# Mask request on SyncE's queue, held-back loads, and paired score products in a four-layer graph kernel

### What is the reference?

```python
# 1: attention, 8 heads of 64
attn = softmax(where(m2, q @ k.T * 64**-0.5, -big)) * 0.33 + 0.33 * adj + 0.33 * exp(-dist)   # dist is adj
x = ln(x + (attn @ v) @ W_out + b_out)
# 2: hypergraph convolution twice, H = adj != 0
h = ln(relu(Dn * (H @ (Be * (H.T @ (x @ W1.T)))) + b1)) * gamma + beta
x = ln(x + Dn * (H @ (Be * (H.T @ (h @ W2.T)))) + b2)
# 3: attention by gates, three hops
e = leaky_relu(sj[None, :] + si[:, None] + ab, 0.2)          # sj, si = (x @ Wv + bv) @ aw
T = adj * exp(e); T = T / T.sum(-1)
x = ln(relu(x @ Wk[0] + T @ x @ Wk[1] + T @ T @ x @ Wk[2] + bk.sum(0)))
# 4: mean of the neighbours
x = ln(relu(concat([x, adj @ x / deg]) @ W3.T))
```

### What does the change do?

- SyncE's queue: the node mask is requested second, after `W_qkv` (before: fifth on ScalarE's queue). `W1` and all later loads of that queue wait until `W_qkv` has landed.
- TensorE's pass: `S_(s, 1)` directly follows `S_(s, 0)`, and both `hT_` transposes follow; before, they alternated. `AT_` moves ahead of `T3_(s-1, 0)`.
- The `bank_` table is dealt anew, and with it the waits that guard reused banks (`after(...)`).
- The heads (groups 0 and 1) and the passes of ScalarE, VectorE and GpSimd are put in a new order. No operation is added or removed.

The list of VectorE and GpSimd, and most of the heads, are left out here.

```diff
-        bank_qk = (1, 6, 4, 5)
+        bank_qk = (0, 2, 2, 0)
...
-        bank_AT = 0
+        bank_AT = 3
         bank_S = (1, 6)
-        bank_PT = (2, 0)
+        bank_PT = (3, 0)
...
+        bank_y0 = (3, 4)
+        bank_ax = (7, 3)
+        bank_h = (5, 7)
+        bank_hT = (3, 5)
+        bank_y1 = (1, 3)
+        bank_xT2 = 1
+        bank_Z01 = (7, 4)
+        bank_Z2 = (6, 1)
+        bank_si = (0, 7)
+        bank_T1 = (7, 4)
+        bank_T2 = (7, 7)
+        bank_xT3 = (4, 5)
+        bank_Z3 = (3, 0)
+        bank_T3 = (6, 6)
+        bank_hw = (0, 3)
...
         def _(sp):
             sp.dma_start(wqkv_raw[:].rearrange("p c h t d -> p c (h t d)"),
                          W_qkv.rearrange("(c p) n -> p c n", p=P)).then_inc(ld_wqkv, 16)
+            sp.dma_start(mask8[:], nodemask).then_inc(ld_mask, 16)
             sp.dma_start(adj_in[:], ag[:, 0:G, :]).then_inc(a_in, 16)
             sp.dma_start(mask_bc8[:], mask_rows[0:1, :].rearrange("a n -> (a n)").partition_broadcast(P)).then_inc(m_in, 16)
+            sp.wait_ge(ld_wqkv, 16)
             sp.dma_start(w1_raw[:], W1.rearrange("(c p) n -> p c n", p=P)).then_inc(ld_w1, 16)
             sp.dma_start(w2_raw[:], W2.rearrange("(c p) n -> p c n", p=P)).then_inc(ld_w2, 16)
             sp.dma_start(xin[:], xg[:, 0:G, :]).then_inc(x_in, 16)
@@ -680,27 +682,26 @@
                     h_(s - 1, 0)
                     h_(s - 1, 1)
...
                 if live(s, 1):
+                    after(pe, act_qk, 4, s, 3)
                     S_(s, 0)
+                    after(pe, dve_hb, 2, s - 1, 2)
+                    S_(s, 1)
                 if live(s - 1, 0):
                     hT_(s - 1, 0)
-                if live(s, 1):
-                    S_(s, 1)
-                if live(s - 1, 0):
                     hT_(s - 1, 1)
                     hw_(s - 1, 0)
                     hw_(s - 1, 1)
+                    after(pe, act_exp, 4, s, 1)
                     y1_(s - 1, 0)
                 if live(s, 1):
                     v_(s, 0)
                 if live(s - 1, 0):
                     y1_(s - 1, 1)
                 if live(s, 1):
-                    after(pe, dve_y1, 2, s - 1, 1)
                     v_(s, 1)
...
                 if live(s - 1, 0):
+                    after(pe, dve_z0, 2, s - 1, 1)
                     si_(s - 1, 1)
                 if live(s + 1, 2):
-                    after(pe, act_Z1, 2, s - 1, 1)
+                    after(pe, act_E, 4, s - 1, 2)
                     qk_(s + 1, 0)
                 if live(s - 1, 0):
                     T1_(s - 1, 0)
                 if live(s + 1, 2):
                     qk_(s + 1, 1)
                 if live(s - 1, 0):
+                    after(pe, dve_z0, 2, s - 1, 2)
                     T1_(s - 1, 1)
                 if live(s, 1):
+                    after(pe, act_qk, 4, s + 1, 1)
                     PT_(s, 1)
...
                     Z3_(s - 1, 1)
-                    after(pe, dve_y0, 2, s, 2)
+                if live(s, 1):
+                    after(pe, dve_zb, 2, s - 1, 1)
+                    AT_(s)
+                if live(s - 1, 0):
                     T3_(s - 1, 0)
-                if live(s, 1):
-                    AT_(s)
                 if live(s + 1, 1):
+                    after(pe, act_qk, 4, s + 1, 2)
                     qk_(s + 1, 2)
                 if live(s - 1, 0):
+                    after(pe, dve_o3, 2, s - 1, 1)
                     T3_(s - 1, 1)
...
             def head():
 
                 mask_column()
-                w1_transposes()
-                pe.wait_ge(set_lo, 2)
                 qk_(0, 0)
                 qk_(0, 1)
+                w1_transposes()
+                pe.wait_ge(act_qk, 1)
+                w2_transposes()
+                pe.wait_ge(act_qk, 2)
                 qk_(0, 2)
-                pe.wait_ge(set_hi, 4)
-                pe.wait_ge(set_lo, 4)
+                gamma_row()
+                qk_(0, 3)
+                S_(0, 0)
+                pe.wait_ge(set_lo, 6)
+                S_(0, 1)
+                beta_row()
                 v_(0, 0)
-                qk_(0, 3)
-                pe.wait_ge(set_hi, 6)
-                pe.wait_ge(set_lo, 6)
-                w2_transposes()
-                S_(0, 0)
+                pe.wait_ge(set_hi, 7)
                 pe.wait_ge(set_lo, 7)
-                S_(0, 1)
-                gamma_row()
                 v_(0, 1)
-                pe.wait_ge(act_exp, 1)
-                beta_row()
-                pe.wait_ge(act_exp, 4)
+                pe.wait_ge(act_exp, 3)
...
             for k in range(QB):
                 act.dma_start(xblk[k * Q:(k + 1) * Q], x_block(0, k)).then_inc(xb_in, 16)
-            act.dma_start(mask8[:], nodemask).then_inc(ld_mask, 16)
 
             copy = ACT.Copy
...
                 if live(s - 2, 0):
                     out_(s - 2, 0)
-                if live(s, 1):
+                    out_(s - 2, 1)
+                if live(s, 1):
+                    qk_(s, 2)
                     qk_(s, 3)
-                    mask_(s)
-                if live(s - 2, 0):
-                    out_(s - 2, 1)
                 if live(s - 1, 0):
                     relu_(s - 1, 0)
                     relu_(s - 1, 1)
+                if live(s, 1):
+                    gate_(s)
+                if live(s - 1, 0):
                     hT_(s - 1, 0)
                     hT_(s - 1, 1)
                 if live(s, 1):
                     exp_(s, 0)
                     exp_(s, 1)
-                if live(s - 1, 0):
+                    v_(s, 0)
+                if live(s - 1, 0):
+                    aT_(s - 1)
                     xT2_(s - 1)
...
```

More of the change, by code:

```diff
@@ L730, in group @@
                 if live(s - 1, 0):
+                    after(pe, dve_o2, 2, s - 1, 1)
                     T2_(s - 1, 1)
@@ L735, in group @@
                 if live(s - 1, 0):
+                    after(pe, dve_y0, 2, s, 1)
                     Z3_(s - 1, 0)
@@ L777, in head @@
                 column_sums()
+                pe.wait_ge(set_copy, 4)
                 PT_(0, 0)
-                pe.wait_ge(set_copy, 4)
+                pe.wait_ge(act_v, 1)
                 qk_(1, 0)
-                qk_(1, 1)
                 PV_(0, 0)
+                W_(0, 0)
                 pe.wait_ge(act_qk, 5)
                 PT_(0, 1)
-                W_(0, 0)
+                qk_(1, 1)
                 PV_(0, 1)
+                pe.wait_ge(dve_y0, 1)
+                AT_(0)
+                pe.wait_ge(set_wkc, 4)
@@ L787, in head @@
                 w3_transposes()
-                pe.wait_ge(dve_y0, 1)
+                W_(0, 1)
                 gate_sums()
-                W_(0, 1)
-                AT_(0)
-                pe.wait_ge(set_wjc, 1)
+                ax_(0, 0)
                 qk_(1, 2)
-                ax_(0, 0)
-                pe.wait_ge(set_lo, 12)
+                pe.wait_ge(set_lo, 13)
+                h_(0, 0)
+                ax_(0, 1)
+                h_(0, 1)
                 qk_(1, 3)
-                ax_(0, 1)
@@ L811, in head @@
                 PT_(1, 0)
+                pe.wait_ge(set_lo, 15)
                 Z_(0, 0)
+                pe.wait_ge(act_v, 3)
                 si_(0, 0)
@@ L815, in head @@
                 Z_(0, 1)
+                pe.wait_ge(act_v, 4)
+                PV_(1, 0)
+                si_(0, 1)
+                qk_(2, 0)
+                pe.wait_ge(act_E, 4)
                 T1_(0, 0)
[L817 to L820, removed]
+                qk_(2, 1)
+                T1_(0, 1)
                 pe.wait_ge(act_qk, 9)
                 PT_(1, 1)
-                T1_(0, 1)
-                qk_(2, 1)
                 T2_(0, 0)
+                W_(1, 0)
                 PV_(1, 1)
-                W_(1, 0)
-                pe.wait_ge(act_qk, 10)
+                pe.wait_ge(dve_Y, 2)
+                xT3_(0, 0)
                 T2_(0, 1)
-                xT3_(0, 0)
+                Z3_(0, 0)
+                xT3_(0, 1)
                 W_(1, 1)
-                xT3_(0, 1)
-                Z3_(0, 0)
+                T3_(0, 0)
                 AT_(1)
                 Z3_(0, 1)
-                T3_(0, 0)
+                ax_(1, 0)
                 qk_(2, 2)
+                pe.wait_ge(dve_o3, 1)
                 T3_(0, 1)
-                ax_(1, 0)
                 ax_(1, 1)
@@ L1072, in group @@
                     x2_(s - 1, 0)
-                    E_(s - 1, 0)
+                    Z1_(s - 1, 0)
+                if live(s, 1):
+                    v_(s, 1)
+                if live(s - 1, 0):
                     after(act, dve_sj, 2, s - 1, 2)
                     Z2_(s - 1, 1)
+                    E_(s - 1, 0)
+                    Z1_(s - 1, 1)
+                    E_(s - 1, 1)
+                    al_(s - 1, 0)
                     x2_(s - 1, 1)
-                    al_(s - 1, 0)
-                    E_(s - 1, 1)
-                    Z1_(s - 1, 1)
+                    al_(s - 1, 1)
```

(274 more changed lines are left out.)

176 lines of the change are left out of this document (59 added, 117 removed).

### What does the profiler show before the change?

The page is one execution under the profiler, slowest core; times in us unless marked ns, Lnnn a source line. Parts: engine busy times, 40 slices in busy tenths (PEclk is TensorE's granted clock), DMA queues, the critical chain, the costliest instruction groups (busy, mean ns, idle before and its releaser), DMA issues.

```text
span 1252.1 us, 32829 instructions
## 1 busy us (share of the span) xinstructions
PE 1214.1 (97%) x9397; PEld 1083.7 (87%) x9397; DVE 1095.7 (88%) x3452; ACT 956.0 (76%) x2783; POOL 487.9 (39%) x1138
## 2 busy tenths in 40 slices
PE   3999999999999999999999999999999999999995
PEld 3888899898889898889898989998889989888974
DVE  2889898999898989998989999899989899989885
ACT  3877877877877777877787887787787787787763
POOL 2633444333444333343433343423344433344432
PEclk9999999999999999999999999999999999999998
DMA  8201111011111111112011111101111101111000
GB/s 232 45 19 32 40 39 29 20 36 30 39 39 38 19 29 30 39 39 39 21 26 32 37 39 39 25 22 36 33 39 39 28 19 38 31 39 30 17 10 9
DMA packets 145702, 45.13 MB, mean 36 GB/s; under 512 B 109584, under 2 KB 144528, under 8 KB 145680
## 3 DMA queue, kind: packets, MB, share of 16 engines
q1 hardware_dynamic: 143248, 44.07, 15.2%
q0 software_dynamic: 240, 0.53, 0.2%
q10 hardware_dynamic: 2192, 0.27, 0.1%
HBM read 36.45 MB, written 8.39 MB: 36 GB/s over the span
## 4 chain that ended last, share of the span: by engine, by line
PE 95%; ACT 2%; DVE 1%; DMA 1%; issue 1%; ACTq 0%; POOL 0%; POOLq 0%; DVEq 0%
PE PS L426 16%; PE PS L427 15%; PE PS L430 15%; PE PS L558 5%; PE PS L505 5%; PE PS L506 5%; PE PS L509 5%; PE PS L548 4%; PE PS L539 4%; PE PS L593 3%; PE PS L577 2%; PE PS L607 2%; PE PS L531 2%; PE PS L620 1%; PE PS L613 1%; PE PS L524 1%
## 5 line engine op out<-in xcount | busy, mean ns | idle before, releaser
L1939 POOL TENSOR_TENSOR rs<-mv,eps_c 128x1 f32<-128x1 f32 x256 | 56.0, 219 | 574.1 <-DVE mv L1295 574.1
L1945 POOL TENSOR_TENSOR rs<-rs,mhalf 128x1 f32<-128x1 f32 x320 | 176.7, 552 | 25.3
L941 ACT ACTIVATE prob<-PS,neg_max 128x128 f32<-128x128 f32 x512 | 180.2, 385 | 1.0 <-DVE neg_max L1371 0.9
L1384 DVE SCALAR_TENSOR_TENSOR prob<-prob,rl,gate 128x128 f32<-128x128 f32 x512 | 145.5, 345 | 3.3
L505 PE MATMUL PS<-xT_hi,wqk_hi 128*128 128x256 f32 x512 | 142.1, 299 | 0.5 <-DVE wqk_lo L1278 0.5
L506 PE MATMUL PS<-xT_hi,wqk_lo 128*128 128x256 f32 x512 | 134.6, 284 | 0.0
L941 ACT ACTIVATION_READ_ACCUMULATOR prob<-PS,neg_max 128x1 f32 x512 | 114.9, 224 | 0.0
L509 PE MATMUL PS<-xT_lo,wqk_hi 128*128 128x256 f32 x512 | 103.2, 283 | 0.0
L505 PEld LDWEIGHTS PS<-xT_hi,wqk_hi 128*128 128x128 f32 x512 | 99.4, 194 | 1.0 <-DVE wqk_lo L1278 0.9
L506 PEld LDWEIGHTS PS<-xT_hi,wqk_lo 128*128 128x128 f32 x512 | 98.6, 193 | 0.0
L1952 POOL TENSOR_SCALAR rs<-mv,rs 128x1 f32<-128x1 f32 x256 | 72.8, 284 | 52.7 <-POOL rs L1945 52.7
(11 more groups left out here) (227 smaller groups left out, 4224.9 us busy)
## 6 DMA issues: line engine op xcount, KB each, us to landing
xin<-in_x_dram SPq DMA_DIRECT2D x32, 256.0 KB, 2.8
out_dram<-xout SPq DMA_DIRECT2D x32, 256.0 KB, 2.2
xblk<-in_x_dram SPq DMA_DIRECT2D x124, 64.0 KB, 2.4
adj_in<-in_adj_dram SPq DMA_DIRECT2D x32, 128.0 KB, 2.1
wrow<-in_adj_dram SPq DMA_DIRECT2D x32, 128.0 KB, 4.5
ablk<-in_adj_dram SPq DMA_DIRECT2D x128, 32.0 KB, 1.9
wqkv_raw<-in_L_gnn_W_qkv_dram SPq DMA_DIRECT2D x1, 1536.0 KB, 7.2
w_raw<-in_L_gnn_W_dram SPq DMA_DIRECT2D x3, 512.0 KB, 13.0
```

Source lines behind the costliest of these rows:

```text
L941: last = act.activation(prob[:, t, h, :], PS[:, bank, k * P:(k + 1) * P], ACT.Exp, bias=neg_max[:, t, h:h + 1], accum_out=row_sum[:, t, h: ...
L1384: dve.scalar_tensor_tensor(prob[:, t, h, :], prob[:, t, h, :], rl[:, t, h:h + 1], gate[:, t], ALU.mult, ALU.add).then_inc(dve_attn, 1)
L1945: return pool.tensor_tensor(rs[:, n, g, 1:2], rs[:, n, g, 0:1], mhalf[:], ALU.pow)
```

### How long did it take before?

| quantity | value |
|---|---|
| median of 3 runs | 1255.99 us (1255.98 to 1257.75) |
| time of the profiled execution | 1253.9 us |
| its span | 1252.1 us |
| granted clock, mean of the span | 0.996 |
| TensorE (PE) busy | 1214.1 us (97%) |
| TensorE weight loads (PEld) busy | 1083.7 us (87%) |
| VectorE (DVE) busy | 1095.7 us (88%) |
| ScalarE (ACT) busy | 956.0 us (76%) |
| GpSimd (POOL) busy | 487.9 us (39%) |
| share of PE in the chain that ended last | 95% |

### Did it help?

New time over old: 1.0089, so slower.

| quantity | before | after |
|---|---|---|
| median | 1256.29 us (4 runs) | 1267.07 us (4 runs, 1266.48 to 1267.74) |
| ratio to before | | 1.0089, 95% interval 1.0077 to 1.0101 |
| time of the profiled execution | 1253.9 us | 1267.1 us |
| its span | 1252.1 us | 1265.1 us |
| granted clock, mean of the span | 0.996 | 0.991 |

The account below looks back on a forecast made before the run. TensorE was taken as the bound in the steady passes (PE busy in 97% of the span). Start -7, pairing -9.5 and uncovered eviction +13.5 gave -3 us, so 1253.0 us, with 8 chances in 10 for 1242 to 1265.

Parts of the forecast that it names:

- The start saves 7 us: Head: earlier mask and freed ScalarE queue bring first products forward, less later weights and a more exposed first softmax; net 7 us saved.
- First product from about 14 us: Head, TensorE: the first attention product, at 22.35 us before, was estimated to start from about 14 us.
- What makes the start earlier: Head: mask lands early as second request on SyncE's queue; ScalarE's queue loses a 3.19 us issue, so weight splits start sooner.
- Pairing the score products saves 0.32 us a pass: Steady pass, TensorE: pairing saves one switch back (0.18 us) and one leaving (perhaps 0.14 us); 9.5 us over 30 passes.
- The copy of hT laid open costs 0.45 us a pass: Steady pass: with both transposes back to back, hw waits for ScalarE's copy of hT; 0.45 us a pass, 13.5 us in all.
- The strongest way to the other side: Loop: new bank table adds PE waits, 0.3 us a pass, and pairing saves only 0.18 us: 1266 us; slower given 0.35.

### Why was the prediction wrong?

The prediction was 1253.0 us, 3 us faster; the kernel took 1267.07 us, about 11 us slower. Two things made it slower, and both were shown by runs. First, VectorE's new list transposes the x block of group 1 before it copies the mask column of group 0, and so VectorE, then ScalarE, then TensorE (PE) wait for a load that is asked for last: with that one transpose moved later the kernel took 1260.46 us. Second, in every pass the two score products, put side by side, leave nothing to cover ScalarE's copy of hT (the transposed hidden layer, which the product hw reads next): with score products and hT transposes alternating again the kernel took 1258.96 us. With both put back it took 1252.89 us, 0.25% less than the kernel before (1255.82 us on the same chip).

- **The start saves 7 us: wrong in the kernel as changed; this is the step that failed most.** The prediction took the gain from the first attention product (22.35 to about 14 us), gave 1.35 us of it back for later weights and a more exposed softmax, and put the new order of VectorE's head at nothing, without reading that order against the loads. The early part is real: the earlier mask and the held-back loads, alone in the old order, brought the first attention product from 22.35 to 18.50 us and the kernel to 1249.40 us, 7.3 us faster (ratio 0.9943, interval 0.9927 to 0.9960); in the profiled executions 4.6 us of that are there by the scores of group 2, with which the steady passes begin. In the changed kernel the product even starts at 17.34 us. But VectorE then stands from 17.53 to 30.22 us at the transpose of group 1's x block, whose requests leave SyncE's queue only from 23.50 us on, and PE stands 5.53 us in the midst of the first scores, after which its work runs at a granted clock of 0.50 for 3.7 us. By the scores of group 2 the changed kernel is 4.7 us behind, not 7 us ahead: a miss of nearly 12 us in a sum of 3. Up to there PE starts 2.5 us earlier than before, waits 5.8 us longer and is busy 1.5 us longer. With the one transpose moved later the mask column came 5.3 us sooner (28.23 in place of 33.55 us), and group 2's scores 6.0 us sooner. The Trainium skill ("Trainium Architecture — The Big Picture", section "Inside one NeuronCore") says that each engine runs its own instruction stream and that they meet only through semaphores. The trace agrees: the splits of the weights and the copy of the mask column, whose data was partly there, stood behind the one operation that had to wait.
- **First product from about 14 us: too early, and not all of the time before it was idle.** It started at 17.34 us, since the x block landed only at about 15.0 us and the split of the weights and the conversion of the mask come behind it on VectorE. In the kernel before, PE had transposes of W1 to do ahead of the product, from 19.85 to 21.82 us, which the new order moves behind the first products. So the product moved forward by 5.0 us, but PE's first work only from 19.59 to 17.07 us: by the prediction's own measure, PE's idle start, 2.5 us were gained.
- **What makes the start earlier: named only in part.** The prediction gave the mask and ScalarE's shorter queue as the reason. But in the kernel before, the last of the x blocks landed at about 18.9 us (issued at 3.04, 15.9 us to landing), hardly ahead of the mask (19.2 us). With the mask moved but the later loads not held back, the kernel gained 1.0 us (1254.81 beside 1255.82 us); the holding back is what brings the x block from 20.2 to 15.5 us, and the median time from issue to landing of its four requests from 14.6 to 11.2 us. What holding back gives without the earlier mask was not tried. The Trainium skill ("DMA: Bandwidth & Descriptors", section "Queues, rings and completion order") says that each DMA engine takes turns between the queues that have work for it. The trace agrees in so far as the small x blocks on ScalarE's queue landed 3.4 us later (median) while SyncE's queue had its weights outstanding.
- **Pairing the score products saves 0.32 us a pass: right in kind, somewhat too large** (and 30 times 0.32 is 9.6, not 9.5). The second scores follow the first after 1.12 us in place of 1.21, and the two groups of hT transposes together hold PE for some 0.82 us in place of 1.00 (an estimate: twice the 0.41 us that a group took with hw right behind it): about 0.27 us.
- **The copy of hT laid open costs 0.45 us a pass: right, slightly too small.** In one pass of the changed kernel the transposes start at 632.27 us, so without the wait hw would start at about 632.27 + 0.82 = 633.09 us; it starts at 633.61, 0.52 us later and 0.05 us after the copy's end. The net is +0.245 us a pass (37.29 to 37.53) where the prediction had +0.13, so 7.1 us in place of 4 over the 29 passes between the scores of group 2 and of group 31. With the pair alone in the old order the pass is 37.53 us as well, and the kernel took 1262.87 us (ratio 1.0052).
- **The strongest way to the other side, waits from the new bank table: not what happened.** Its time, 1266 us, lies close to the measured one by luck: with the alternation put back the pass is 37.28 us and PE waits for nothing in the loop, new banks and all.
- **The end** (from group 31's scores on), for which the prediction had no term, is 1.2 us longer. Within the new orders it is 1.8 to 2.0 us shorter with the alternation than with the pair (70.39 and 70.23 beside 72.16 and 72.23 us). The pair alone in the old order does not lengthen it (71.04 beside 70.99 us). PE's waits there are nearly equal (15.9 us in the changed kernel, 15.7 us with the alternation). What differs is the clock: in the changed kernel it is at 0.50 for 3.4 us in which PE is busy throughout, from 1212.80 to 1216.20 us, a stretch that the runs with the alternation don't have. With the transpose of the x block moved later, and the pair kept, the clock is likewise at 0.50 for 3.4 us more (1247.50 to 1250.90 us). At half the clock that is about 1.7 us (an estimate: half of 3.4). Why the clock falls once more there is not shown.

What stays open is the rest of the head. With the transpose moved later the scores of group 2 start at 98.50 us, 3.3 us behind the 95.18 us of the early mask in the old order. PE's work without the long first wait begins 0.75 us later there (17.63 beside 16.88 us), PE waits 1.1 us longer (2.6 beside 1.5 us) and is busy 1.5 us longer (78.3 beside 76.8 us). No run took these apart.

### What carries over to other kernels?

A new order of one engine's list has to be read against the arrival of its data: walk each list in order and ask of each operation that waits for a load when that load is requested, because everything behind it, ready or not, waits too (here VectorE for 12.7 us and PE for 5.5). Two like products side by side save their switch only if the operations that are now side by side behind them don't uncover an eviction: compare the switch saved (here about 0.27 us) with the wait for the copy that lost its cover (here about 0.52 us) before pairing. And moving a small request forward may gain little by itself; here it gained 1.0 us alone and 7.3 us together with holding back the large requests that were under way at the same time as the block needed next.

### What did the runs show of the hardware?

- A pause of PE of 5.5 us in the head (29.4 to 35.0 us) cost more than itself: the granted clock was 1.00 from 26 to 30 us, 0.50 from 32 to 38 us and 1.00 again from 39 us, and the score products of graph 1 took 2.28 us in place of the 1.20 us in the run without the pause. The Trainium skill ("TensorE: Matmul & The Clock Gate", section "What's actually happening") gives the lower level, 1.2 GHz, as that of an idle or cold engine. The trace agrees: the clock fell while PE did nothing.
- A group of four plain float32 transposes held PE for 0.59 us with a score product behind it (half the rows of contraction) and for 0.41 us with a product of the whole array behind it; a score product followed by its like took 1.11 to 1.12 us, followed by transposes 1.20 to 1.21 us.
